# Front stage of a four-block kernel: similarities and their transposes summed on TensorE, three batches normalised on GpSimd

### Which function is being tuned?

```python
# block 1, for each batch b: h = ctx_512, adj_raw = layernorm(x)
sim = einsum('bhnd,bhmd->bnm', Q, K) / (sqrt(d) * H)
threshold = top_k(sim, k)[0][:, :, -1:]            # k = 76 of 256
A = sigmoid(sim) * (sim >= threshold)
A = (A + swapaxes(A, -1, -2)) * 0.5
x = x + (1 - gamma) * layernorm(x) + gamma * A
# block 2
ln = layernorm(x)
route = sigmoid(ln @ router_w)                     # then each token goes to its best expert
```

### Which lines change?

- TensorE writes the sum of `adj` and its transpose to PSUM: for each tile a product of the identity with `adj` (256 columns), then two products of blocks of `adj` with the identity (128 columns each), which accumulate onto it. VectorE's addition (L735) and its buffer `asum` go away; the addition to `x` reads PSUM.
- For batches 0, 1 and 2 GpSimd normalises the rows after its reciprocal deviation. Batch 3 is still normalised on VectorE.

```diff
--- before.py
+++ after.py
@@ -72,7 +72,6 @@
         sig = big[:, 18432:20480].rearrange("p (t m) -> p t m", t=T)
         adj = big[:, 20480:22528].rearrange("p (t m) -> p t m", t=T)
         left = big[:, 22528:23040].rearrange("p (b m) -> p b m", b=2)
-        asum = big[:, 23040:23552].rearrange("p (b m) -> p b m", b=2)
         ctx_sb = big[:, 23552:24064].rearrange("p (t d) -> p t d", t=T)
         rT = big[:, 24064:24576].rearrange("p (c n) -> p c n", c=C)
 
@@ -194,7 +193,7 @@
         names = """x_in0 x_in1 ctx_in w0_in gam_in router_in rope_k_in wkr_in w1q_in kcq_in wo_in kckv_in
             gate_in up_in down_in zero_out ident_ok masks_ok kvr_ok ctxT_ps ctxT_ok g_ps g_ok uT_ps uT_ok
             sim_ps sim_ok sig_ok kvrT_ps kvrT_ok a_ps a_ok wkr_zero wrT_ps wrT_ok fold_ps fold_ok woT_ps woT_ok m_ps m_ok
-            gam_ok adj_ok adjT_ps stat_ok base_ok x1_ok stat1_ok rstd_ok ln_ok
+            gam_ok adj_ok asum_ps stat_ok base_ok x1_ok stat1_ok rstd_ok ln_ok
             lnT_ps lnT_ok logit_ps route_ok onehot_ok rank_ps pos_ok slot_ok scat_out
             xs_in0 xs_in1 xs_in2 xsT_ps xsT_ok gate_ps up_ps silu_ok hid_ok hidT_ps hidT_ok y_ps ys_ok wst_ok wst3_ok counts_ok ys_out0 ys_out1
             yg_in0 yg_in1 yg_in2 yg_in3 yg_in4 yg_in5 yg_in6 yg_in7 rope_q_in stat2_ok rstd2_ok ln2_ok ln2T_ps ln2T_ok
@@ -377,7 +376,14 @@
                 if b + 1 < B:
                     base(b + 1)
                 pool.wait_ge(S["stat1_ok"], 2 * b + 2)
-                inv_std(2 * b, 2).then_inc(S["rstd_ok"], 1)
+                ins = inv_std(2 * b, 2)
+                if b == B - 1:
+                    ins.then_inc(S["rstd_ok"], 1)
+                else:
+                    link(pool, "pool_step", n, ins)
+                    for t in (2 * b, 2 * b + 1):
+                        pool.tensor_scalar(ln_sb[:, t, :], x_sb[:, t, :], mv[:, t, 0:1], rstd[:, t:t + 1],
+                                           ALU.subtract, ALU.mult).then_inc(S["ln_ok"], 1)
 
             pool.wait_ge(S["zero_out"], 16)
             pool.wait_ge(S["pos_ok"], 1)
@@ -714,8 +720,6 @@
 
                     if b and r == 5:
                         new_x(b - 1)
-                    if b and r == 8:
-                        normalize(b - 1)
                 dve.wait_ge(S["sig_ok"], b + 1)
                 for i in range(2):
                     dve.wait_ge(S["dve_step"], at[i])
@@ -726,16 +730,12 @@
 
             def new_x(b):
 
-                dve.wait_ge(S["adjT_ps"], b + 1)
+                dve.wait_ge(S["asum_ps"], b + 1)
                 dve.wait_ge(S["base_ok"], 2 * b + 2)
                 dve.wait_ge(S["gam_ok"], 2)
-                dve.wait_ge(S["adj_ok"], 2 * b + 2)
                 for i in range(2):
                     t = 2 * b + i
-                    link(dve, "dve_step", n, dve.tensor_tensor(asum[:, i, :], ps[adjT_bank(b)][:, i * N:(i + 1) * N], adj[:, t, :], ALU.add))
-                for i in range(2):
-                    t = 2 * b + i
-                    dve.scalar_tensor_tensor(out=x_sb[:, t, :], in0=asum[:, i, :], scalar=gam[:, 3:4],
+                    dve.scalar_tensor_tensor(out=x_sb[:, t, :], in0=ps[adjT_bank(b)][:, i * N:(i + 1) * N], scalar=gam[:, 3:4],
                                              in1=x_sb[:, t, :], op0=ALU.mult, op1=ALU.add).then_inc(S["x1_ok"], 1)
                 for i in range(2):
                     t = 2 * b + i
@@ -743,7 +743,7 @@
                     moments(t, "stat1_ok")
 
             def normalize(b):
-                dve.wait_ge(S["rstd_ok"], b + 1)
+                dve.wait_ge(S["rstd_ok"], 1)
                 for t in (2 * b, 2 * b + 1):
                     dve.tensor_scalar(ln_sb[:, t, :], x_sb[:, t, :], mv[:, t, 0:1], rstd[:, t:t + 1],
                                       ALU.subtract, ALU.mult).then_inc(S["ln_ok"], 1)
@@ -1099,10 +1099,13 @@
                 elif b:
                     pe.wait_ge(S["route_ok"], b)
                 for i in range(2):
+                    pe.matmul(ps[adjT_bank(b)][:, i * N:(i + 1) * N], ident[:, :], adj[:, 2 * b + i, :], start=True, stop=False,
+                              skip_group_check=True)
                     for j in range(2):
-                        mm = pe.transpose(ps[adjT_bank(b)][:, i * N + j * P:i * N + (j + 1) * P],
-                                          adj[:, 2 * b + j, i * P:(i + 1) * P], ident[:, :])
-                mm.then_inc(S["adjT_ps"], 1)
+                        mm = pe.matmul(ps[adjT_bank(b)][:, i * N + j * P:i * N + (j + 1) * P],
+                                       adj[:, 2 * b + j, i * P:(i + 1) * P], ident[:, :], start=False, stop=(j == 1),
+                                       skip_group_check=True)
+                mm.then_inc(S["asum_ps"], 1)
 
             pe.wait_ge(S["sim_ok"], T)
             for b in range(B):
```

### What does the profiler show before the change?

One profiled execution on the slowest core, in us unless ns is written; L12 is line 12 of the kernel. 1 busy time (PEld: TensorE's weight loads), 2 busy tenths in 40 slices (PEclk: granted clock), 3 DMA queues, 4 the chain that ended last, 5 costly groups with the idle time before them and its releaser, 6 DMA issues.

```text
span 496.2 us, 8405 instructions
## 1 busy us (share of the span) xinstructions
PE 410.7 (83%) x2810; PEld 277.7 (56%) x2810; DVE 355.9 (72%) x855; ACT 274.0 (55%) x675; POOL 153.2 (31%) x278
## 2 busy tenths in 40 slices
PE   5878953209999945589999999999999999889974
PEld 2476632202344323466777777777777777666742
DVE  3999997314777724738788888888888885658774
ACT  4465720114777730126856666666766666657873
POOL 5977331140000016344444333344443331101100
PEclk9999975558999995789999999999999999999996
DMA  6983659850111006300000000000000000000001
GB/s 201 314 224 103 213 190 374 254 166 12 44 45 45 22 27 203 132 0 2 0 1 1 3 0 1 1 1 1 2 0 2 1 0 2 2 0 1 21 22 43
DMA packets 32649, 33.21 MB, mean 67 GB/s; under 512 B 10592, under 2 KB 27488, under 8 KB 32352
## 3 DMA queue, kind: packets, MB, share of 16 engines
q1 hardware_dynamic: 31840, 30.59, 19.7%
q0 software_dynamic: 768, 2.10, 1.2%
HBM read 27.96 MB, written 4.72 MB: 66 GB/s over the span
## 4 chain that ended last, share of the span: by engine, by line
PE 65%; DVE 20%; DMA 4%; issue 3%; ACT 3%; POOL 2%; SPq 0%; ACTq 0%; DVEq 0%; POOLq 0%
PE psum L1238 17%; PE psum L1171 10%; PE psum L1261 7%; PE psum L1250 6%; PE psum L1283 6%; DVE big L710 6%; PE psum L1271 6%; PE psum L1309 5%; DVE m L703 5%; DMA big<-moe_out,pos 2%; PE psum L1379 2%; POOL moe_in L385 1%; PE psum L1388 1%; PE psum L1196 1%; DVE stats L684 1%
## 5 line engine op out<-in xcount | busy, mean ns | idle before, releaser
L1238 PE MATMUL psum<-lnT,a_all 128*128 128x256 f32 x384 | 97.8, 408 | 6.5 <-DVE big L883 5.8
L1238 PEld LDWEIGHTS psum<-lnT,a_all 128*128 128x128 f32 x384 | 74.9, 202 | 28.5 <-issue 15.7
L883 DVE TENSOR_TENSOR big<-psum,rope_sb 128x768 f32<-128x768 f32 x64 | 58.2, 952 | 40.3 <-PE psum L1238 34.5
L404 POOL TENSOR_TENSOR big<-big 64x512 f32<-64x512 f32 x32 | 40.5, 1266 | 121.2 <-DVE big L883 121.1
L587 ACT ACTIVATE ln_sb<-psum,nmax 128x256 f32<-128x256 f32 x128 | 60.2, 481 | 16.6 <-DVE nmax L891 16.6
L900 DVE TENSOR_SCALAR ln_sb<-ln_sb,rsum 128x256 f32<-128x256 f32 x128 | 63.0, 552 | 1.1
L599 ACT COPY big<-psum 128x512 f32<-128x512 f32 x64 | 34.4, 589 | 43.2 <-PE psum L1271 43.2
L809 DVE COPY wst<-big 128x1024 f32 x45 | 30.1, 692 | 29.7 <-PE psum L1175 16.5
L891 DVE TENSOR_REDUCE nmax<-psum 128x2 f32<-128x512 f32 x64 | 41.2, 686 | 5.8 <-PE psum L1261 5.4
L519 ACT COPY ln<-big 128x1024 f32 x30 | 31.3, 1048 | 24.5 <-PE psum L1175 16.5
L405 POOL TENSOR_TENSOR big<-big 64x512 f32<-64x512 f32 x32 | 40.7, 1271 | 1.9
(11 more groups left out here) (196 smaller groups left out, 861.5 us busy)
## 6 DMA issues: line engine op xcount, KB each, us to landing
big<-in_L_ffn_gate_w_dram SPq DMA_DIRECT2D x1, 4096.0 KB, 15.8
big<-in_L_ffn_up_w_dram SPq DMA_DIRECT2D x1, 4096.0 KB, 14.3
big<-in_L_ffn_down_w_dram SPq DMA_DIRECT2D x2, 2048.0 KB, 9.0
big<-in_L_xattn_Wq_dram SPq DMA_DIRECT2D x1, 2048.0 KB, 11.7
big<-in_L_xattn_Wo_dram SPq DMA_DIRECT2D x1, 2048.0 KB, 11.1
big<-in_L_xattn_w_kc_q_dram SPq DMA_DIRECT2D x1, 1536.0 KB, 16.5
moe_in<-zero SPq DMA_DIRECT2D x1, 1280.0 KB, 6.0
ln_sb<-moe_in SPq DMA_DIRECT2D x10, 128.0 KB, 2.2
```

The source lines that it names most:

```text
L883: ins = dve.tensor_tensor(prod[:, s % 2, at, :], q, rope_sb[:, k], ALU.mult)
L1238: mm = pe.matmul(ps[j // 2][:, (j % 2) * N:(j % 2 + 1) * N], a_all[:, p, c, at:at + P], lnT[:, c, b * N:(b + 1) * N], start=(c == 0), stop ...
```

### How fast was the old version?

| | before |
|---|---|
| time, median of 3 runs | 494.44 us (493.49 to 496.59) |
| time of the profiled execution | 497.95 us |
| its span | 496.2 us |
| PE / DVE / ACT / POOL busy | 83% / 72% / 55% / 31% |
| chain that ended last, by engine | PE 65%, DVE 20%, DMA 4%, issue 3%, ACT 3%, POOL 2% |
| chain, lines of the front stage | DVE L710 6%, DVE m L703 5%, DVE L684 1% |

### Did it help?

Run time stayed within half a per cent, down by 0.4%.

| | before | after |
|---|---|---|
| time, median | 494.8 us (493.49 to 497.75, 12 runs) | 493.0 us (491.45 to 495.2, 12 runs) |
| ratio, with 95% interval | 1 | 0.996 (0.9944 to 0.9977) |
| profiled execution: time, span | 497.95 us, 496.2 us | 493.09 us, 491.2 us |
| VectorE busy | 355.9 us | 350.2 us |
| TensorE busy | 410.7 us | 415.1 us |

The kernel became 1.8 us faster, not the 4.4 us of the forecast. The profiled execution of before took 3.2 us more than its median, so the two spans, 5.0 us apart, overstate the gain; what follows compares the front stage piece by piece.

What follows compares the result with a forecast made beforehand. VectorE was taken to bound the kernel where the change acts. 494.4 - 5.4 (work off VectorE) + 1.0 (DMA traffic and slower PSUM read), with batch 3 net nothing, gave 490.0 us, range 487.5 to 493.0.

Steps and rivals of the forecast that it cites:

- TensorE's new sum: TensorE, front stage: the new group of products adds 1.0 us at half clock, about 0.5 us a batch at full clock.
- VectorE as the limit, and 5.4 us off its path: Top-k rounds, batches 0 to 2: VectorE bounds; six additions (2.7 us) and six normalisations (about 2.7 us) leave its path.
- TensorE's order of work had room: TensorE, batches before 3: extra products cost about 0.5 us each at full clock, which its order of work can absorb.
- Batch 3 nets to nothing: Batch 3, exposed: 1.0 us of products added on TensorE against 0.9 us of additions removed; net nothing.
- GpSimd does the normalisation off the path: Batches 0 to 2: GpSimd normalises at about 1.3 us a tile, off the path; each router is needed only later.
- DMA traffic takes part of an earlier scatter, 1 us with the slower read: Scatter, some 5 us earlier, meets a 4 MB expert load delayed 1 to 2 us; 1 us lost, including slower PSUM read.
- The slower read from PSUM: Addition to `x` on VectorE: reading PSUM is slower, counted within the 1 us shared with DMA traffic.

### Why was the prediction wrong: each FP32 product was counted at half its length?

**The main cause.** The forecast gave TensorE's new sum 1.0 us more than the transposes at the low clock and 0.5 us at the full one. It took 3.8 us against 1.1 at a granted clock of 0.50 (batch 3) and 1.75 us against 0.43 at full clock (batch 0): 2.7 and 1.3 us more. With the sum moved to TensorE alone the kernel took 494.89 us (ratio 1.0006, 0.9994 to 1.0019), so the sum gains nothing; with the normalisation moved to GpSimd alone it took 492.9 us (ratio 0.9958), as fast as the whole change (493.0, ratio 0.996). The measured gain of 1.8 us is the normalisation's.

**VectorE as the limit, and 5.4 us off its path.** Half right. The amounts were right: six additions and six normalisations left, and VectorE's top-k rounds close up. But VectorE was the limit only before the change. TensorE's sums took 1.3, 2.4 and 1.5 us more than the transposes in batches 0, 1 and 2 (in batch 1 the granted clock fell to 0.50 halfway through), and it became late: VectorE waits 0.98 us for batch 0's sum and 0.71 us for batch 2's. The last selection came 3.4 us earlier: 5.4 less 1.7 of waits, and 0.3 that isn't assigned. The forecast said that TensorE's order of work had room; in the trace after it has 1 us left in batch 1 (the sum ends at 51.8 us, VectorE takes it at 52.9) and none in batches 0 and 2, where the sum stands behind six heads or behind four pairs of folded weights and a router. With batch 0's sum ahead of the heads, where TensorE sits idle for 3 us, the kernel took 491.16 us (ratio 0.9930, 0.9911 to 0.9950); its one trace, of a slow execution (494.15 us), shows that wait gone and a longer one, 1.9 us, in batch 2.

**Batch 3 nets to nothing.** Wrong, and the largest term: the group is 2.7 us longer, 0.9 us of additions go, and the stretch from the last selection to the last router's transposes grew from 6.0 to 7.7 us. The sum for the front is -3.4 + 1.7 = -1.7 us, against -1.6 in the trace and -1.8 in the time. That this stretch is exposed was shown by forming batch 3's sum twice: the group grew by 1.7 us, the first expert product came 1.3 us later and the kernel took 494.99 us, 2.0 more. That the low clock makes it dear was shown by keeping TensorE busy ahead of it: the same group took 1.8 us at a granted clock of 1.00. The Trainium skill, page "TensorE: Matmul & The Clock Gate", section "What's actually happening", has the array at 1.2 GHz when idle and 2.4 GHz when busy. For batch 3 the traces agree, with half the clock and about twice the length (3.8 against 1.8 us). In batch 1 the granted clock fell to 0.50 at 50 us with TensorE at work, behind waits of only 0.68 and 0.36 us, so a long idle time isn't the only thing ahead of a low clock here.

**GpSimd does the normalisation off the path.** Right. Two tiles took 2.44 us there, and nobody waited for them.

**DMA traffic takes part of an earlier scatter, 1 us with the slower read.** The delay was there, the loss wasn't. TensorE's lateness delayed the 4 MB expert load by 3.7 us (issued at 74.02 us, before at 70.37), more than the 1 to 2 forecast. The DMA engines, taken as nearly full from 70 to 104 us, were so in the trace before only from 72 us, and at 0.58 from 90 to 95. The median time of the eight scatters (the writes of the token rows to DRAM) from issue to landing rose from 2.7 to 4.3 us. But the last of them, for which the expert stage waits, landed 2.40 us after its issue, as before (2.39), and from the last router's transposes to the first expert product it took 25.0 us in both traces. With less traffic (the rotation tables loaded later) the kernel was no faster, 493.62 us. With TensorE kept busy ahead of batch 3's sum the last scatter was issued 1.8 us earlier than in the change and landed after 4.50 us, and the kernel took 494.06 us (ratio 0.9969); with the later tables as well it landed after 2.39 us, and the kernel took 491.8 us (ratio 0.9933, with intervals that overlap a little).

**The slower read from PSUM.** No run shows it: two additions to `x` took 0.88 us from SBUF and 0.88 us from PSUM.

Not settled: why batch 3 left as before, in the otherwise whole change, took 492.62 us and not some 491.3. Its trace, of its fastest execution (491.31 us), has the expected 6.0 us in that stretch, a last scatter that landed 2.58 us after its issue, and a first expert product 3.4 us earlier than in the change, of which 2.0 us are left at the end of the span. What the slower executions lost, and what was lost behind the scatter, stays open.

### What carries over to other kernels?

What is taken off the path early can be lost at the next limit, so follow one late event (here the landing of the last scatter) through every variant.

### What did the runs show of the hardware?

- The clock is part of the price. TensorE had been idle for 4.4 us ahead of batch 3's sum, the granted clock was 0.50, and the sum took 3.8 us; kept at work it took 1.8. Where the sum was formed twice the clock rose after some 4 us, and the same pieces of the group fell from 0.85 to 0.44 us each. In batch 1 the clock fell in the middle of the sum, which took 2.85 us and not 1.75.
- TensorE's pace over batch 0's heads differs between executions: 24 instructions on one line took 6.14 us in the trace of before and 7.04 us in that of after, with the same code. One such instruction lasts 527 ns up to about 31 us before and up to about 32.6 us after, then 326 to 340 ns, though the row of the granted clock shows 1.00 for both stretches. The difference is as large as VectorE's wait for batch 0's sum, 0.98 us.
- With the DMA engines still at work on weights and tables, the last scatter took 4.50 us from issue to landing in one kernel; with the tables out of the way 2.39 us. Traffic of the same kind doesn't always do it: with batch 3 as before, weights issued 2.4 us and the scatter 1.7 us earlier than there, it took 2.58 us.
